# Layer norm, value projection and wide attention of a layer merged into one block

## What was changed

The two wide attentions have one block each instead of three: `layer_norm` becomes a class whose steps are called by the attention's block, `values_by_parts` goes, and its work moves into `wide_attention`. There the high and low parts of h are made per batch while the layer norm of later batches still runs, the weight of the values is split by GpSimd instead of ScalarE and VectorE, and the clearing of the query and key operands begins the block. The first 8 of the 32 value jobs (batch 0) come before the head loop; the other 24 are set among the scores of windows 0, 1 and 2, two behind each of the four score tiles. Value jobs have three PSUM banks, those of the value product and of the output projection, instead of four; ScalarE and VectorE copy them out in turns. The normalised x and the loaded weight of the values lie in the tile that later holds the exponentials, the small layer norm results in that of the context.

Beside that, the set-up makes five rows of gates instead of eight, the zeros tile has 512 columns instead of 1,024 (16 zero-filling transfers of half the size), and the split of the expert weights reads one column of zeros, broadcast. Cut to its core:

```diff
-ZERO_FILLS = L3_SLOTS * P // (P * 1024)
+ZERO_FILLS = L3_SLOTS * P // (P * S)
 PV_COLS = 96
 NEG = -1.0e30
+GATE_ROWS = [(l, 0) for l in range(LAYERS)] + [(LAYERS - 1, 1)]
...
-    rows = [(l, k) for l in range(LAYERS) for k in range(2)]
+    rows = GATE_ROWS
...
+class LayerNorm:
+    def __init__(self, core, layer, half, ps, xm, small):
+        self.core, self.layer, self.half, self.ps, self.xm = core, layer, half, ps, xm
+        names = ("stats", "aggr", "var", "std", "rstd", "shift", "normed_dve", "normed_act", "transposed", "h")
+        (self.stats, self.aggr, self.var, self.std, self.rstd, self.shift, self.xn_dve, self.xn_act, self.tr,
+         self.done) = (signal(core, f"ln_{n}") for n in names)
+        self.ends = {f"ln_{n}": B for n in names}
...
+    def transpose(self, pe, b):
+        pe.wait_ge(*self.xn_dve(b + 1))
+        pe.wait_ge(*self.xn_act(b + 1))
+        if b >= 2:
+            pe.wait_ge(*self.done(b - 1))
+        for q in range(Q):
+            mm = pe.transpose(self.ps[:, b % 2, q * P:(q + 1) * P], self.xm[:, Q * b + q, :], self.core.ident[:])
+        mm.then_inc(self.tr.sem, 1)
+    def modulate(self, act, b):
+        core, layer, half = self.core, self.layer, self.half
+        act.wait_ge(*self.tr(b + 1))
+        act.activation(core.h[:, b * S:(b + 1) * S], self.ps[:, b % 2, :], ACT.Identity,
+                       bias=core.shift[:, layer, half, b:b + 1],
+                       scale=core.scale[:, layer, half, b:b + 1]).then_inc(self.done.sem, 1)
+LN_SMALL = 12 * NT
...
-def values_by_parts(core, name, w, width):
...
-def wide_attention(core, layer, causal, wq, wk, wo, bo):
+def wide_attention(core, layer, causal, wv, wq, wk, wo, bo):
...
+    V_JOBS = [(Q * b + q, c) for b in range(B) for c in range(2) for q in range(Q)]
+    V_BANKS, V_FIRST = 3, 8
...
+        ln = LayerNorm(core, layer, 0, p_ps, pt[:, 0].rearrange("p q (r d) -> p (q r) d", d=P), ctx_t)
+        wv_s = pt[:, 2, 0:2, :]
+        wv_hi, wv_lo = tmp("wv_high", [P, 2, S], F32R), tmp("wv_low", [P, 2, S], F32R)
+        tokens = lambda b: slice(b * S, b * S + S)
+        v_bank = lambda n: o_ps[:, n % V_BANKS, :] if n % V_BANKS < 2 else y_ps[:]
+        v_jobs_in = lambda j, i: range(V_FIRST + 8 * j + 2 * i, min(V_FIRST + 8 * j + 2 * i + 2, len(V_JOBS)))
...
-                for g in range(WS):
+                load(0)
+                sp.dma_start(wv_s.rearrange("p c n -> p (c n)"), wv).then_inc(wv_loaded.sem, 16)
+                for g in range(1, WS):
...
+                def split_values(c):
+                    pool.tensor_tensor(wv_hi[:, c, :], wv_s[:, c, :], core.zeros[:, 0:S], ALU.add).then_inc(wv_high.sem, 1)
+                    pool.wait_ge(*wv_high(c + 1))
+                    pool.tensor_tensor(wv_lo[:, c, :], wv_s[:, c, :], wv_hi[:, c, :].bitcast(F32), ALU.subtract)\
+                        .then_inc(wv_split.sem, 1)
+                pool.memset(k_b[:].bitcast(F32), 0.0).then_inc(cleared.sem, 1)
                 split(0)
+                pool.memset(q_b[:].bitcast(F32), 0.0).then_inc(cleared.sem, 1)
+                pool.wait_ge(*wv_loaded(16))
+                split_values(0)
+                split_values(1)
                 split(1)
+                pool.wait_ge(*w_split(2))
+                for h in range(2):
+                    pool.wait_ge(*cleared(2 + h))
+                    pool.memset(k_b[max_rows(h), h::2, :].bitcast(F32), 1.0).then_inc(cleared.sem, 1)
+                pool.wait_ge(*cleared(4))
                 pool.tensor_tensor(ident_r[:], core.ident[:], core.zeros[:, 0:P], ALU.add).then_inc(cleared.sem, 1)
                 pool.memset(to_rows[:], 0.0).then_inc(cleared.sem, 1)
-                pool.wait_ge(*cleared(2))
+                pool.wait_ge(*cleared(6))
                 for h in range(2):
                     pool.memset(to_rows[:, h, h * 16:h * 16 + 16], 1.0).then_inc(cleared.sem, 1)
-                for m in (q_b, k_b):
-                    pool.memset(m[:].bitcast(F32), 0.0).then_inc(cleared.sem, 1)
-                for h in range(2):
-                    pool.wait_ge(*cleared(6 + h))
-                    pool.memset(k_b[max_rows(h), h::2, :].bitcast(F32), 1.0).then_inc(cleared.sem, 1)
                 pool.wait_ge(*loaded(32))
                 for b in range(B):
                     if b:
                         pool.wait_ge(*x_biased(b))
                     pool.wait_ge(*bo_gated(b + 1))
+                    pool.wait_ge(*ln.xn_dve(b + 1))
+                    pool.wait_ge(*ln.xn_act(b + 1))
...
+                def values(n):
+                    t, c = V_JOBS[n]
+                    if n < 2 * Q and n % Q == 0:
+                        pe.wait_ge(*wv_split(c + 1))
+                    if n % (2 * Q) == 0:
+                        pe.wait_ge(*h_split(t // Q + 1))
+                    if n >= V_BANKS:
+                        m = n - V_BANKS
+                        pe.wait_ge(*(v_by_act if m % 2 else v_by_dve)(m // 2 + 1))
+                    at = slice(t * P, (t + 1) * P)
+                    three_passes(pe, v_bank(n), core.h_hi[:, at], core.h_lo[:, at], wv_hi[:, c, :], wv_lo[:, c, :])\
+                        .then_inc(v_full.sem, 1)
...
+                        pe.wait_ge(*h_split(batch(g) + 1))
...
+                    if c == 0 and g == 0:
+                        pe.wait_ge(*v_by_act(len(V_JOBS) // 2))
+                        pe.wait_ge(*v_by_dve(len(V_JOBS) // 2))
...
+                    def scores_and_values(i):
+                        if j < NJ:
+                            scores(j, i)
+                        for n in v_jobs_in(j, i):
+                            values(n)
+                    scores_and_values(0)
                     if has_v and chunk:
                         totals(g)
                     if has_t:
...
                         times_v(g, chunk)
                     if has_t:
                         scores_t(j - 1, 0)
-                    if j < NJ:
-                        scores(j, 1)
+                    scores_and_values(1)
                     if has_t:
                         scores_t(j - 1, 1)
-                    if j < NJ:
-                        scores(j, 2)
+                    scores_and_values(2)
                     if has_v:
                         times_v(g, chunk + 1)
                     if has_t:
                         scores_t(j - 1, 2)
-                    if j < NJ:
-                        scores(j, 3)
+                    scores_and_values(3)
...
-                project(0, 0, None)
-                project(0, 1, q_made(2))
+                for b in range(B):
+                    ln.transpose(pe, b)
+                    if b == 2:
+                        project(0, 0, None)
+                for n in range(V_FIRST):
+                    values(n)
+                    if n == 3:
+                        project(0, 1, q_made(2))
                 project(1, 0, k_made(2))
+                pe.wait_ge(*cleared(CLEARS))
...
+                def high_of_h(b):
+                    act.wait_ge(*ln.done(b + 1))
+                    act.copy(core.h_hi[:, tokens(b)], core.h[:, tokens(b)]).then_inc(h_high.sem, 1)
+                def copy_values(n):
+                    t, c = V_JOBS[n]
+                    if n % 2:
+                        act.wait_ge(*v_full(n + 1))
+                        act.copy(core.v[:, t, c * S:c * S + S], v_bank(n)).then_inc(v_by_act.sem, 1)
...
-                    if 1 <= j <= NJ:
-                        for i in range(Q):
+                    for i in range(Q):
+                        if 1 <= j <= NJ:
                             exps(j - 1, i)
-                act.wait_ge(*cleared(CLEARS))
+                        for n in v_jobs_in(j, i):
+                            copy_values(n)
+                ln.root(act, 0)
+                for b in range(B):
+                    if b + 1 < B:
+                        ln.root(act, b + 1)
+                    ln.normalise_rest(act, b)
+                    if b:
+                        ln.modulate(act, b - 1)
+                        high_of_h(b - 1)
+                act.wait_ge(*cleared(2))
                 for h in range(2):
                     high_of_q(h)
-                for h in range(2):
-                    high_of_k(h, half)
-                    high_of_k(h, other).then_inc(k_high.sem, 1)
+                ln.modulate(act, B - 1)
+                high_of_h(B - 1)
+                for n in range(V_FIRST):
+                    if n == 4:
+                        for h in range(2):
+                            high_of_k(h, half)
+                            high_of_k(h, other).then_inc(k_high.sem, 1)
+                    copy_values(n)
...
+                def low_of_h(b):
+                    dve.wait_ge(*h_high(b + 1))
+                    dve.tensor_tensor(core.h_lo[:, tokens(b)], core.h[:, tokens(b)],
+                                      core.h_hi[:, tokens(b)].bitcast(F32), ALU.subtract).then_inc(h_split.sem, 1)
```

(116 more changed lines are left out.)

139 lines of the change are left out of this document (26 added, 113 removed).

## What the kernel has to compute

```python
def _L0_attn_ref(x, Wq, Wk, Wv, Wo, bo):
    q = (x @ Wq).reshape(b, s, H, DH)
    k = (x @ Wk).reshape(b, s, H, DH)
    v = (x @ Wv).reshape(b, s, H, DH)
    scores = jnp.einsum('bqhd,bkhd->bhqk', q, k) * SCALE
    attn = jax.nn.softmax(scores, axis=-1)
    out = jnp.einsum('bhqk,bkhd->bqhd', attn, v).reshape(b, s, H * DH)
    return out @ Wo + bo
...
mod = (_silu(L0_c) @ L0_wmod).reshape(L0_c.shape[0], 6, 1, -1)
sa, ca, ga, sb, cb, gb = (mod[:, 0], mod[:, 1], mod[:, 2], mod[:, 3], mod[:, 4], mod[:, 5])
ga = (2 * (ga >= 0) - 1) * jnp.maximum(jnp.abs(ga), 0.25)
h = _layernorm(x, axis=-1) * (1 + ca) + sa
x = x + ga * _L0_attn_ref(h, L0_attn_Wq, L0_attn_Wk, L0_attn_Wv, L0_attn_Wo, L0_attn_bo)
h = _layernorm(x, axis=-1) * (1 + cb) + sb
x = x + gb * _L0_ffn_ref(...)
```

## Baseline

| | us |
|---|---|
| time, median of 3 (lowest to highest) | 2434.79 (2434.47 to 2434.96) |
| the profiled execution, its time / its span | 2429.67 / 2428.0 |
| TensorE busy in the span | 1945.9 (80%) |
| VectorE busy | 1646.1 (68%) |
| ScalarE busy | 1230.0 (51%) |
| GpSimd busy | 976.1 (40%) |

### Its profile

How to read it: one execution, slowest core, us unless ns; L and a number is a source line. 1 busy time by engine, 2 the same in 40 slices (tenths; PEclk the granted TensorE clock), 3 DMA queues, 4 the chain that set the end, 5 groups by cost and what they waited for, 6 DMA issues and landing times. The chain is left out here.

```text
span 2428.0 us, 33089 instructions
## 1 busy us (share of the span) xinstructions
PE 1945.9 (80%) x10220; PEld 1263.0 (52%) x10220; DVE 1646.1 (68%) x3044; ACT 1230.0 (51%) x2172; POOL 976.1 (40%) x1594
## 2 busy tenths in 40 slices
PE   6699999994999599984999975599579999974062
PEld 5355555553777334433777762488446555544061
DVE  3477777764999356645999964599467777755132
ACT  3466666653788345543555543255466666632030
POOL 0566666661221323322212100244167777750515
PEclk8799999996999779886999976699789999995596
DMA  3022222122210000002111000244112222220262
GB/s 121 21 32 28 27 30 31 27 25 61 74 63 18 9 1 1 1 1 70 50 58 37 18 1 5 78 143 130 30 14 34 34 34 34 34 23 1 70 198 62
DMA packets 119854, 104.80 MB, mean 43 GB/s; under 512 B 23740, under 2 KB 103287, under 8 KB 119543
## 3 DMA queue, kind: packets, MB, share of 16 engines
q1 hardware_dynamic: 116376, 94.61, 16.9%
q0 software_dynamic: 3328, 8.33, 1.1%
HBM read 74.36 MB, written 11.80 MB: 35 GB/s over the span
## 5 line engine op out<-in xcount | busy, mean ns | idle before, releaser
L756 ACT ACTIVATE probs_t<-p_ps 128x512 f32<-128x512 f32 (+3 forms) x512 | 257.7, 517 | 205.1 <-PE p_ps L655 191.6
L795 DVE TENSOR_REDUCE neg_max<-s_ps 128x1 fp32r<-128x512 f32 (+3 forms) x512 | 296.5, 579 | 75.2 <-PE s_ps L638 46.8
L1670 DVE TENSOR_TENSOR a_low_e<-weighed_e,a_high_e 128x512 fp32r<-128x512 f32 (+1 forms) x324 | 268.9, 830 | 0.3
L666 PE MATMUL o_ps<-probs_t,v 128*64 128x512 f32 (+3 forms) x1024 | 234.4, 537 | 2.4 <-POOL probs_t L559 2.4
L79 PE MATMUL up_ps<-h_high_e,w_high_e 128*128 128x512 f32 (+1 forms) x520 | 210.0, 404 | 19.3 <-DVE h_low_e L1694 19.1
L1611 ACT CAST a_high_e<-weighed_e 128x512 fp32r<-128x512 f32 (+1 forms) x324 | 199.4, 615 | 50.9 <-DVE weighed_e L1665 49.4
L651 PE MATMUL p_ps<-q_parts,k_parts_a 128*128 128x512 f32 (+3 forms) x512 | 218.3, 426 | 3.2 <-ACT probs_t L756 3.2
L1397 POOL TENSOR_TENSOR w_high_e<-w_slot_e,zeros 128x256 fp32r<-128x256 f32 (+3 forms) x49 | 75.0, 1532 | 361.9 <-PE up_ps L81 210.6
L81 PE MATMUL up_ps<-h_high_e,w_low_e 128*128 128x512 f32 (+1 forms) x520 | 206.8, 398 | 0.0
L80 PE MATMUL up_ps<-h_low_e,w_high_e 128*128 128x512 f32 (+1 forms) x520 | 206.5, 397 | 0.0
L635 PE MATMUL s_ps<-k_parts_a,q_parts 128*128 128x512 f32 (+3 forms) x512 | 187.1, 367 | 12.2 <-DVE z_inverse L809 11.6
(11 more groups left out here) (315 smaller groups left out, 4509.5 us busy)
## 6 DMA issues: line engine op xcount, KB each, us to landing
g_slot_e<-g_rows SPq DMA_DIRECT2D x66, 512.0 KB, 4.1
h_feat<-z_inverse SPq DMA_DIRECT2D x512, 32.0 KB, 2.7
slots_in<-zeros SPq DMA_DIRECT2D x8, 512.0 KB, 7.3
wq_slot<-l_wq SPq DMA_DIRECT2D x64, 64.0 KB, 2.3
wk_slot<-l_wk SPq DMA_DIRECT2D x64, 64.0 KB, 1.9
w_slot_e<-l_w SPq DMA_DIRECT2D x16, 256.0 KB, 2.8
se_xb<-slots_in SPq DMA_DIRECT2D x16, 256.0 KB, 3.4
se_w<-l_w SPq DMA_DIRECT2D x16, 256.0 KB, 3.5
```

The source lines that it names most:

```text
L666: mm = pe.matmul(o_ps[half(h), g % 2, seen(c)], core.v[:, batch(g) * Q + c, f:f + DV], pt[:, j % 4, c, seen(c)], start=c == 0, stop=c == Q ...
L756: act.activation(pt[:, j % 4, i, seen(i)], p_ps[:, i % 2, seen(i)], ACT.Exp).then_inc(probs.sem, 1)
L795: dve.tensor_reduce(nm[:, j % 2, i:i + 1], s_ps[:, i % 2, 0:keys(i)], AX_X, ALU.max, negate=True)\
L1670: dve.tensor_tensor(a_lo[:, u % 4, :], a_f[:, u % 4, :], a_hi[:, u % 4, :].bitcast(F32), ALU.subtract)\
```

## Expected

Three successive blocks with no engine full bound the way to first scores, then TensorE bounds the windows. 2 x (34 - 14) + 3.5 = 43.5 us off 2434.8 gives about 2391; predicted 2390 us, 2372 to 2407 8 times in 10.

## Timing with the edit

Change in run time: -2.3%.

The changed kernel takes 2376.74 us (median of 4 runs, 2375.71 to 2377.69) against 2434.63 us for the kernel before (median of 4, 2430.97 to 2434.96): a ratio of 0.9765, 95% interval 0.9749 to 0.9782, or 57.9 us on the medians.

A forecast was written before the change was run, and what follows sets the result against it.

The forecast's parts named there:

- the sum: Whole forecast: 2 x (34 - 14) + 3.5 = 43.5 us off 2434.8, so about 2391 us.
- The way from the layer norm's first statistics to the first scores: Wide attentions, layers 0 and 3: 63.9 and 63.5 us before, about 30 us left before the loop, 34 us less each.
- The matmuls that come back: First windows: 72 matmuls of 24 moved value jobs, 18 us, partly hidden but waiting on copies; charged 14 us per layer.
- The set-up: Before layer 0: three of eight gate rows of 9.46 us go, 3.5 us less.
- the broadcast zeros "at nothing, being off the path": Broadcast zeros operand: put at nothing, being off the path.
- The other term put at nothing: New zeros transfers: put at nothing, being off the path.
- The rival: Both wide attentions: TensorE stalls 1 us per job, 48 us, no matmuls hidden; 12.5 us more, near 2447 us; slower 0.02.

## Looking back

### Why the prediction was right, and what it had mis-sized

**The main cause.** The kernel became faster because the two wide attentions became 21.65 and 20.18 us shorter, 41.8 of the 52.3 us between the two profiled executions, and more than half of the 41.8 us was waiting at the head of their old block. There the first query projection was full at 78.00 us, and ScalarE took it out only at 84.73 us, released by GpSimd's last clear. Moving only GpSimd's clearing of the query and key operands and the first loads and splits of their weights into the values block of the kernel before, where GpSimd was idle, shortened the two attentions by 11.7 and 12.4 us, 24.1 us in all. (In the changed kernel the clears stand elsewhere, at the start of the merged block, so the 24.1 us are the size of these waits and not a run of this edit alone.) What else one block for values and attention brings, the projections among the value products and the splits by batch, gave another 3.4 us (the changed kernel with the norm apart and all values ahead of the loop against that run). Setting 24 of the 32 value jobs among the first three head steps gave 6.7 and 6.6 us (the changed kernel with the norm apart, with and without it), 13.3 us. Overlapping the layer norm gave 1.3 us in layer 0 and lost 0.2 us in layer 3. These steps sum to the 41.8 us; in another order they would share differently, as the norm's part did with the values first (0.3 and 2.3 us). The same code took 478.27 and 479.82 us in layer 3 in two traces, so differences of some 1.6 us in a layer, the norm's among them, are not told apart from scatter.

**The forecast.** It said 2390 us with 2372 to 2407 us, faster with 0.96. The time is 2376.74 us: the direction was right and the time lies in the range, but the gain was 57.9 us on the medians, 52.3 us in the traces, where the sum had 43.5 us. Of the 8.8 us between the traces and the sum, 6.9 us are in the expert stages of layers 0 and 1, which the sum had left out.

**The way from the layer norm's first statistics to the first scores: 34 us less per layer forecast.** It became 31.7 us less in layer 0 (63.9 to 32.1 us) and 30.2 us less in layer 3 (63.5 to 33.2 us). The norm was guessed to stretch from 11 to 19 us by standing in the same queues as the splitting of h; it stretched to 21.8 us, in part by waits beside GpSimd that were not in the sum (below).

**The matmuls that come back: 14 us per layer forecast.** The sum had 18 us of matmuls for the 24 moved jobs, and 4 us less after weighing what hides against what waits. The first three head steps (windows 0 to 2) became 9.9 and 10.1 us longer. In layer 0 TensorE was busy in them for 13.5 of 17.9 us before and for 26.5 of 27.8 us after: 13.0 us more work, and 3.1 us less standing. The work grew by less than 18 us for two reasons in the rows. At full clock the moved matmuls follow each other every 0.23 us, so 72 of them are an estimated 16.6 us; and the first window before had still run at half clock (0.50 granted from 94.0 to 99.6 us), while after it runs at 1.00. Two errors against each other, 2 to 4 us too much on the way and 4 us too much for the matmuls, make the net forecast of 20 us per layer meet 21.65 and 20.18 us as closely as it does; that closeness is luck.

**The set-up: 3.5 us forecast, 1.75 us measured.** Three of eight gate rows were taken as three eighths of 9.46 us. The group of matmuls went from 9.46 to 7.53 us, that is from 1.2 us a row to 1.5 us; why a row costs more was not looked into.

**The step that failed: the broadcast zeros "at nothing, being off the path".** The split of the expert weights is on GpSimd, which waits for work in those stages; that it now reads one column of zeros, broadcast, was therefore put at nothing. Alone in the kernel before, that one line gave 7.9 us (2431.16 to 2423.28 us, ratio 0.997 with 0.9956 to 0.9983). In all kernels with it the expert stages of layers 0 and 1 take 234.9 to 235.6 and 331.8 to 333.3 us, in all without it 238.5 to 238.7 and 336.6 to 340.3 us. It works through VectorE, the busiest engine in these stages, if only just (208.2 of 238.6 us and 295.1 of 336.6 us, TensorE 205.7 and 291.9 us): an instruction of VectorE ran 1.58 us beside the wide read and 1.35 us beside the broadcast one, and 0.69 us undisturbed, and with the one line VectorE's busy time fell by 3.5 and 4.7 us where the two stages fell by 3.8 and 3.2 us. An engine off the path had a hand on one that is on it. The other term put at nothing, the smaller zeros tile and its transfers, was not run alone.

**The rival, TensorE stalled at each of the 24 jobs by three banks and queued copies,** would have cost 1 us a job. TensorE stood for only 1.3 of the 27.8 us of windows 0 to 2, and with all 32 jobs ahead of the loop the attentions became 7.7 and 4.1 us longer, not shorter, so the interleaving pays.

**Why the overlapped norm gives so little.** Beside GpSimd's work the norm's VectorE instructions are held: a pair of `tensor_scalar` took 2.79 us, ending just behind a 2.23 us clear of GpSimd, where it takes 0.60 us in the norm's own block. The norm lasts 21.8 us in place of 11.6 us, and the first scores come 32.1 us after its first statistics against 32.0 us with the norm apart. The Trainium skill, "SBUF — State Buffer", section "Who interferes with whom", says that a VectorE instruction in a two-port mode, which `tensor_scalar` can enter, and one of GpSimd block each other for the whole instruction, and that a VectorE instruction with two SBUF inputs contends with a GpSimd one that reads SBUF. The trace agrees in both places, 2.79 us against 0.60 us and 1.58 us against 0.69 us; in which mode the `tensor_scalar` ran it does not show. Of the 10.2 us by which the norm became longer, the trace gives 5.5 us to the four pairs (2.79, 2.71, 1.56 and 0.87 us in place of 0.60 us each) and 2.2 us to the order of ScalarE's queue: the last transposes were done at 47.19 us, and the last modulation began at 49.42 us, behind four copies of query parts. This is read from the trace; no run overlapped the norm without GpSimd's work beside it.

**Left open.** The medians differ by 5.6 us more than the traces. The kernel before took from 2422.41 to 2439.43 us over the runs of this study, so this much is within its own spread; no cause is claimed for it, nor for the changes in the narrow attention, the gated scan and the last stage.

### What to carry to other kernels

Where blocks follow one another, look at what each engine waits for at the start of a block, and ask which of it (clears, loads, splits of weights) could have run in the block before on an engine that was idle there: moving only that gave 24.1 us here, more than overlapping the computation itself (13.3 us for the value jobs among the scores, about 1 us for the layer norm). Before counting on an overlap, see whether the two sides share more than their data: a layer norm on VectorE beside clears on GpSimd took nearly twice its time, and the overlap was worth no more than the scatter of the stage. In the same way an instruction on an engine with time to spare is not free while a busy one runs beside it: shortening GpSimd's split alone made the kernel 7.9 us faster.

### What was not expected of the hardware

A GpSimd `tensor_tensor` whose second operand is one broadcast column of the tile is quicker than the same with a full-width tile. By shape, in the changed kernel (busy us, mean ns):

```profile
L1446 POOL TENSOR_TENSOR w_high_e<-w_slot_e,zeros 128x512 fp32r<-128x512 f32 x16 | 22.1, 1383 | 129.8 <-PE up_ps L82 81.3 <-DMA w_slot_e<-l_w 26.5 <-PE y_ps L82 21.9
L1446 POOL TENSOR_TENSOR w_high_e<-w_slot_e,zeros 128x256 fp32r<-128x256 f32 x17 | 17.1, 1007 | 38.3 <-DMA mult_slot_e<-l_mult 38.3
L1446 POOL TENSOR_TENSOR w_high_e<-w_slot_e,zeros 128x896 fp32r<-128x896 f32 x8 | 15.1, 1891 | 162.9 <-PE up_ps L82 131.8 <-DMA w_slot_e<-l_w 31.1
```

In the kernel before, with the full-width tile, the same three took 1643, 1105 and 2402 ns. So 128x896 is 21% shorter and 128x512 16%. These means hold what GpSimd waits beside VectorE. Where no VectorE instruction ran, at the start of the stage, the split shows its own time; from the kernel before, then from the one with the broadcast column alone:

```profile
575.45 1.26 POOL L1397 TENSOR_TENSOR w_high_e<-w_slot_e,zeros 128x512 fp32r<-128x512 f32 x1 [1.35 <-DMA w_slot_e<-l_w]
...
574.98 1.04 POOL L1397 TENSOR_TENSOR w_high_e<-w_slot_e,zeros 128x512 fp32r<-128x512 f32 x1 [1.33 <-DMA w_slot_e<-l_w]
```

Undisturbed it is 1.04 us in place of 1.26 us for 128x512, 1.68 in place of 2.08 us for 128x896 and 0.61 in place of 0.72 us for 128x256, so the broadcast operand is quicker by itself. Beside VectorE, the full-width 128x512 split took 1.63 to 1.82 us. That the neighbour matters shows in layer 2 too: there the subtraction of 128x256 that makes the low part, which the one line leaves as it was, fell from a mean of 1137 ns to 736 ns, where its undisturbed time is 0.72 us.
